# First stage reordered: input in quarters, one-hot ahead of the attention, no barrier after the stage

**Profiler page.** The page is one execution under the profiler, slowest core; times in us unless marked ns, Lnnn a source line. Parts: engine busy times, 40 slices in busy tenths (PEclk is TensorE's granted clock), DMA queues, the critical chain, the costliest instruction groups (busy, mean ns, idle before and its releaser), DMA issues.

```text
span 509.1 us, 8325 instructions
## 1 busy us (share of the span) xinstructions
PE 454.5 (89%) x2408; PEld 302.7 (59%) x2408; DVE 314.2 (62%) x1084; ACT 261.2 (51%) x669; POOL 196.6 (39%) x275
## 2 busy tenths in 40 slices
PE   1999868699879999998999989998979999999993
PEld 1675426376546676676766658864545566666562
DVE  5039584955847767877998963546553465422567
ACT  1454204455637676776887861117892247345112
POOL 1035903455848776754111000103831165221220
PEclk9999997789999999998999999999999999999998
DMA  8990108078860111001000009768211101110023
GB/s 287 192 250 1 43 0 196 3 114 119 114 109 18 26 43 42 2 2 42 3 2 0 1 3 345 274 218 297 73 32 31 32 30 44 52 43 21 23 79 107
DMA packets 35752, 42.15 MB, mean 83 GB/s; under 512 B 10144, under 2 KB 29728, under 8 KB 35200
## 3 DMA queue, kind: packets, MB, share of 16 engines
q1 hardware_dynamic: 34608, 38.64, 29.2%
q0 software_dynamic: 1104, 3.02, 1.7%
HBM read 27.22 MB, written 6.04 MB: 65 GB/s over the span
## 4 chain that ended last, share of the span: by engine, by line
PE 55%; DVE 15%; SPq 10%; ACT 8%; issue 7%; DMA 2%; POOL 1%; DVEq 1%; ACTq 0%; POOLq 0%
PE ps L1565 13%; PE ps L1579 7%; SPq L412 6%; PE ps L1494 5%; PE ps L1269 4%; SPq L401 4%; PE ps L233 3%; PE ps L226 3%; PE ps L1331 3%; PE ps L1477 3%; PE ps L1376 3%; PE ps L225 2%; DVE EXP L255 2%; PE ps L1286 2%; DVE R L246 2%
## 5 line engine op out<-in xcount | busy, mean ns | idle before, releaser
L269 POOL TENSOR_SCALAR MB<-MB,ri 128x128 f32<-128x128 f32 (+1 forms) x128 | 69.9, 559 | 53.9 <-DVE ri L261 53.4
L279 ACT ACTIVATE MB<-MB,mx 128x128 f32<-128x128 f32 (+1 forms) x128 | 57.1, 447 | 57.2 <-DVE mx L246 57.1
L246 DVE CUSTOM_DVE_ANT_0 MB<-ps,tables 128x128 f32<-128x128 f32 (+1 forms) x128 | 40.4, 353 | 29.5 <-PE ps L226 29.2
L1565 PE MATMUL ps<-EXP,rope_feat 128*128 x120 | 54.2, 594 | 0.2 <-issue 0.2
L279 ACT ACTIVATE R<-R,mx 128x128 f32<-128x128 f32 (+1 forms) x128 | 48.8, 446 | 9.8 <-DVE mx L246 9.6
L749 DVE TENSOR_TENSOR MB<-MB,ps 128x512 f32<-128x512 f32 x23 | 15.8, 687 | 56.6 <-ACT MB L1249 29.6
L1249 ACT ACTIVATE MB<-ps 128x512 f32<-128x512 f32 x23 | 13.7, 597 | 61.4 <-PE ps L1565 61.3
L255 DVE COPY EXP<-ps 128x384 f32<-128x384 f32 x80 | 43.7, 548 | 2.0 <-PE ps L233 2.0
L246 DVE CUSTOM_DVE_ANT_0 R<-ps,tables 128x128 f32<-128x128 f32 (+1 forms) x128 | 39.2, 353 | 4.4 <-PE ps L226 3.1
L1331 PE MATMUL ps<-EXP,y 128*128 128x512 f32 x64 | 35.7, 642 | 6.6 <-DVE q_tail L562 3.0
L902 POOL TENSOR_TENSOR rstd<-ve,half_neg 128x2 f32<-128x2 f32 (+1 forms) x9 | 7.8, 869 | 79.4 <-DVE ve L685 52.4
(11 more groups left out here) (258 smaller groups left out, 1053.9 us busy)
## 6 DMA issues: line engine op xcount, KB each, us to landing
EXP<-in_w_gu SPq DMA_DIRECT2D x8, 1024.0 KB, 11.3
R<-R SPq DMA_DIRECT2D x64, 64.0 KB, 2.0
EXP<-in_w_dn SPq DMA_DIRECT2D x8, 512.0 KB, 12.0
EXP<-in_w_nope SPq DMA_DIRECT2D x1, 2048.0 KB, 11.4
EXP<-in_w_o SPq DMA_DIRECT2D x1, 2048.0 KB, 14.2
EXP<-xn SPq DMA_DIRECT2D x16, 128.0 KB, 4.6
EXP<-EXP SPq DMA_DIRECT2D x16, 128.0 KB, 4.8
MB<-sorted_rows SPq DMA_DIRECT2D x15, 128.5 KB, 2.0
```

The costliest lines, as they stand in the source:

```text
L246: last = nc.vector.tensor_tensor_reduce(out=c.scr[l % c.scr_depth][:, lo:hi], in0=ps[:, c.banks[l % c.depth], lo:hi], in1=mask[:, lo:hi], ...
L269: last = nc.gpsimd.tensor_scalar(v[:, lo:hi], v[:, lo:hi], ri[:, at, k + q:k + q + 1], 1.0, ALU.mult, ALU.mult)
L279: last = nc.scalar.activation(c.prob[l % c.prob_depth][:, lo:hi], c.scr[l % c.scr_depth][:, lo:hi], ACT.Exp, bias=c.least(l, q), scale=-1. ...
L1565: last = mm_(ps[:, bank, :], rows(k), weight(m, k * 2 * FF + w * FF, FF), start=(k == 0), stop=(k == 1))
```

**Old kernel.**

- median of 3 runs: 514.59 us (512.63 to 515.12)
- profiled execution: 511.14 us, its span 509.1 us
- busy: PE, DVE, ACT, POOL: 454.5 us (89%), 314.2 us (62%), 261.2 us (51%), 196.6 us (39%)
- PE busy in 0 to 10, 10 to 15, 15 to 45 us: 0, 3.88, 30.00 us
- PE busy in 45 to 50, 50 to 55, 55 to 70 us: 4.84, 2.13, 15.00 us
- PE busy in 70 to 80, 80 to 100 us: 5.82 of 10, 15.17 of 20 us
- granted clock of PE, 0 to 70, 70 to 80, 80 to 100 us: 1.00, 0.76, 0.78
- first scores of the latent attention: 76.27 us

**Computes.**

```python
xn = layernorm(x)                                   # x: 4 x 256 x 256, 1024 rows
# latent attention
q = rmsnorm(xn @ wq_a.T, q_a_ln_w) @ wq_b.T         # 192 latents, then 16 heads of 128 + 64
ckv = xn @ wkv_a.T                                  # 64 latents + 64 for the rotary part
kv = rmsnorm(ckv[..., :64], kv_a_ln_w)
q_pe, k_pe = rope(q_pe), rope(ckv[..., 64:])
scores = (q_nope @ q_absorb @ kv.T + q_pe @ k_pe.T) * SCALE   # causal softmax
s = ((softmax(scores) @ kv) @ out_absorb.T) @ wo.T
# gated attention
gating = softmax(xn @ W_gate.T); indicator = one_hot(argmax(gating))
q, k, v = split(xn @ W_qkv.T)
k_shared = einsum('bth,bthd->btd', indicator, k)    # one head's key and value for each token
v_shared = einsum('bth,bthd->btd', indicator * max(gating), v)
g = silu(softmax(causal(q @ k_shared.T / 4)) @ v_shared)
x = x + s * g
# then a recurrent layer and a mixture of 8 experts over the same 1024 rows
```

**Modification.**

- x is loaded in four quarters of two tiles. Layer norm goes quarter by quarter, with four square roots of two columns on GpSimd in place of one of eight.
- TensorE turns tile t and then multiplies tile t-2 by the input weights; ScalarE's copies follow in that order.
- The one-hot is made as soon as the input product is copied, before the rotary keys. GpSimd multiplies tile by tile as keys and values come, with the staging of query weights in between.
- TensorE turns the query latents after six of the eight key-value tiles.
- The sums over the one-hot (`kred`), `vsh` and `krep` are made by VectorE ahead of the output weights' copies, not between the first attention units; `krep` has another place. The exponential of the gates runs ahead of the key-value copies.
- The rotated queries of head pair 0 are added before the four copies of the gated attention's queries, not after them.
- `phase_end(0)` is gone from all engines. TensorE waits for eight weight copies, and SP for `no_keys`.
- The later layer norms use the same helper functions, with the counts of their semaphores raised by 3.

```diff
-            for h in range(2):
-                load(f"s_x{h}", x_res[:, 4 * h:4 * h + 4, :], x_v[:, 4 * h:4 * h + 4, :])
+            for h in range(4):
+                load(f"s_x{h}", x_res[:, 2 * h:2 * h + 2, :], x_v[:, 2 * h:2 * h + 2, :])
...
             swap(0, 0)
             swap(0, 1)
-            phase_end(eng, 0)
...
+            eng.wait_ge(sem("s_kz"), 1)
             eng.dma_start(free_rows[:, :, 0:D], zeros.unsqueeze(1).broadcast_to([P, NBLK, D]))\
# VectorE
-            normalise(1, x_res, xn, "s_xn0", lambda t: dve.wait_ge(sem(f"s_x{t // 4}"), 16) if t % 4 == 0 else None)
+            for k in range(4):
+                dve.wait_ge(sem(f"s_x{k}"), 16)
+                variance(k, x_res)
+                if k >= 1:
+                    normed_rows(k - 1, k, "s_xn0")
+            normed_rows(3, 4, "s_xn0")
+            dve.wait_ge(sem("s_small"), SMALL)
+            dve.wait_ge(sem("s_praw"), NT)
+            link(nc.vector.tensor_copy(glog, praw[:, :, QL + KVL + ROPE:W_IN]))
...
+            tell(tt(oneh, io, bc(small[:, 7, :]), ALU.is_equal), "s_onehot")
...
+            dve.wait_ge(sem("s_gtmp"), 2 * NT)
+            for w in range(2):
+                link(nc.vector.tensor_reduce(kred[:, w], gtmp[w], X, ALU.add))
+            dve.wait_ge(sem("s_gexp"), 1)
+            link(nc.vector.tensor_reduce(small[:, 8, :], gsm, X, ALU.add))
+            link(nc.vector.reciprocal(small[:, 9, :], small[:, 8, :]))
+            tt(vsh[:, :, 0:HD], kred[:, 1], small[:, 9, :].unsqueeze(2).broadcast_to([P, NT, HD]), ALU.mult)
...
+            tell(last, "s_krep")
             output_weights(0)
             output_weights(1)
+            dve.wait_ge(sem("s_late"), LATE)
             sine(0, 0)
             sine(0, 1)
             output_weights(2)
             output_weights(3)
+            rotated_a(0)
+            rotated_b(0)
             for g in range(2):
                 for h in range(2):
                     dve.wait_ge(sem("s_QTp"), 2 * g + h + 1)
...
-            rotated_a(0)
-            rotated_b(0)
-            phase_end(dve, 0)
-            def gating(l):
...
# GpSimd
-            pool.wait_ge(sem("s_late"), LATE)
-            stage(0)
-            stage(1)
             pool.wait_ge(sem("s_onehot"), 1)
-            pool.wait_ge(sem("s_kvraw"), NT)
-            for w in range(2):
-                for t in range(NT):
+            for t in range(NT):
+                pool.wait_ge(sem("s_kvraw"), t + 1)
+                for w in range(2):
                     tt(gtmp[w][:, t], kvraw[:, t, w * D:(w + 1) * D].rearrange("p (h d) -> p d h", h=NH),
                        oneh[:, t, :].unsqueeze(1).broadcast_to([P, HD, NH]), ALU.mult).then_inc(sem("s_gtmp"), 1)
+                if t == 3:
+                    pool.wait_ge(sem("s_late"), LATE)
+                    stage(0)
+                if t == 5:
+                    stage(1)
             cosine(0, 0)
             cosine(0, 1)
-            phase_end(pool, 0)
# TensorE
+            pe.wait_ge(sem("s_ident"), 16)
+            for t in range(NT + 2):
+                if t < NT:
+                    rows_turned(t)
+                if t == 2:
+                    pe.wait_ge(sem("s_win"), 16)
+                if t >= 2:
+                    inputs(t - 2)
...
+            for t in range(NT - 2):
+                keys_values(t)
             pe.wait_ge(sem("s_wprep_sb"), 4)
             pe.wait_ge(sem("s_qs"), 1)
...
                 last.then_inc(sem("s_latT"), 1)
+            keys_values(NT - 2)
+            keys_values(NT - 1)
             pe.wait_ge(sem("s_kc"), 1)
...
-            phase_end(pe, 0)
+            pe.wait_ge(sem("s_wprep_sb"), 8)
```

More of the change, by code:

```diff
@@ L171, in recurrent_kernel @@
         oneh = MB[:, 4608:4736].rearrange("p (t h) -> p t h", h=NH)
-        krep = RB[:, 8192:9216].rearrange("p (t r d) -> p t r d", t=NT, r=8)
+        krep = RA[:, 5120:6144].rearrange("p (t r d) -> p t r d", t=NT, r=8)
         glog = oneh
@@ L464, in _ @@
             eng.wait_ge(sem("s_out"), 16 * len(LAST))
-        def layer_norm_stats(eng, link, src, wait=None):
-            for t in range(NT):
[L469 to L475, removed]
         @block.vector
@@ L488, in _, with variance @@
             tsc = nc.vector.tensor_scalar
[L490 to L496, removed]
+            def variance(k, src):
+                for t in (2 * k, 2 * k + 1):
+                    last = nc.vector.bn_stats(st[:, t, :], src[:, t, :])
+                link(last)
+                for t in (2 * k, 2 * k + 1):
+                    last = nc.vector.bn_aggr(mv[:, t, :], st[:, t, :])
+                link(last)
+                tsc(ve[:, 2 * k:2 * k + 2], mv[:, 2 * k:2 * k + 2, 1], 1e-5, None, ALU.add).then_inc(sem("s_var"), 1)
@@ L497, in normalise, with normed_rows @@
+            def normed_rows(k, roots, signal):
+                dve.wait_ge(sem("s_rstd"), roots)
+                for t in (2 * k, 2 * k + 1):
+                    tsc(xn[:, t, :], x_res[:, t, :], mv[:, t, 0:1], rstd[:, t:t + 1], ALU.subtract, ALU.mult)\
                         .then_inc(sem(signal), 1)
             nc.vector.memset(ones[:, :], 1.0).then_inc(sem("s_ones"), 1)
-            normalise(1, x_res, xn, "s_xn0", lambda t: dve.wait_ge(sem(f"s_x{t // 4}"), 16) if t % 4 == 0 else None)
+            for k in range(4):
[3 more added lines that the diff above has]
+                    normed_rows(k - 1, k, "s_xn0")
@@ new lines, in _ @@
+            normed_rows(3, 4, "s_xn0")
+            dve.wait_ge(sem("s_small"), SMALL)
+            dve.wait_ge(sem("s_praw"), NT)
+            link(nc.vector.tensor_copy(glog, praw[:, :, QL + KVL + ROPE:W_IN]))
+            gm = small[:, 6, :]
+            bc = lambda v: v.unsqueeze(2).broadcast_to([P, NT, NH])
+            io = iota[:, :].unsqueeze(1).broadcast_to([P, NT, NH])
+            link(nc.vector.tensor_reduce(gm, glog, X, ALU.max))
+            tt(gsm, glog, bc(gm), ALU.subtract).then_inc(sem("s_gsub"), 1)
@@ L503, in _ @@
+            link(tt(oneh, glog, bc(gm), ALU.is_equal))
+            link(nc.vector.scalar_tensor_tensor(oneh, oneh, -float(NH), io, ALU.mult, ALU.add))
+            link(nc.vector.tensor_reduce(small[:, 7, :], oneh, X, ALU.min))
+            link(tsc(small[:, 7, :], small[:, 7, :], float(NH), None, ALU.add))
+            tell(tt(oneh, io, bc(small[:, 7, :]), ALU.is_equal), "s_onehot")
             for k in range(2):
@@ L506, in _ @@
                                       ps[:, 4 + k, :].rearrange("p (n c) -> p n c", n=4)).then_inc(sem("s_wprep_sb"), 1)
+            dve.wait_ge(sem("s_sumsq"), NT)
+            tsc(small[:, 0, :], small[:, 2, :], 1.0 / QL, 1e-6, ALU.mult, ALU.add)
+            tsc(small[:, 1, :], small[:, 3, :], 1.0 / KVL, 1e-6, ALU.mult, ALU.add).then_inc(sem("s_ms"), 1)
             for k in range(2):
@@ L510, in _ @@
                                       ps[:, 6 + k, :].rearrange("p (n c) -> p n c", n=4)).then_inc(sem("s_wprep_sb"), 1)
[L512 to L516, removed]
             dve.wait_ge(sem("s_rms"), 1)
@@ L540, in _ @@
             tell(last, "s_kc")
[L542 to L553, removed]
             for k in range(2):
@@ L584, in rotated_b @@
                 tt(qh[n % 2][1][0:64, :], raw[0:64, :], rot[0:64, :], ALU.add).then_inc(sem("s_qB"), 1)
+            dve.wait_ge(sem("s_gtmp"), 2 * NT)
[5 more added lines that the diff above has]
+            tt(vsh[:, :, 0:HD], kred[:, 1], small[:, 9, :].unsqueeze(2).broadcast_to([P, NT, HD]), ALU.mult)
+            nc.vector.memset(vsh[:, :, HD:], 1.0)
+            link(nc.vector.tensor_copy(khi.bitcast(f32r), kred[:, 0]))
+            for q in range(8):
+                last = tt(krep[:, :, q, :], kred[:, 0], khi, ALU.subtract) if q // 2 % 2 else nc.vector.tensor_copy(krep[:, :, q, :], khi)
+            tell(last, "s_krep")
             output_weights(0)
             output_weights(1)
+            dve.wait_ge(sem("s_late"), LATE)
             sine(0, 0)
@@ L596, in _ @@
                     nc.vector.scalar_tensor_tensor(q_lo[:, g, v], bank, -FSCALE, q_hi[:, g, v], ALU.mult, ALU.subtract)
-            nc.vector.memset(vsh[:, :, HD:], 1.0)
-            rotated_a(0)
-            rotated_b(0)
-            phase_end(dve, 0)
-            def gating(l):
[L605 to L618, removed]
             for u in range(UNITS + 3):
@@ L627, in _ @@
                     dve_turned(dve, mla, u - 3, (u - 3) % mla.U, (u - 7) // 2 + 1 if u >= 7 else None)
-                if i == 0:
-                    gating(l)
                 if u in (2, 3):
@@ L678, in _ @@
                 tell(tt(x_res[:, v, :], x_res[:, v, :], y[:, v, :], ALU.add), "s_spr")
[L679 to L689, removed]
+                variance(k, x_res)
+                normed_rows(k, 5 + k, "s_xn1")
             def k_rows(h):
@@ L791, in normed @@
                 link(last)
-                dve.wait_ge(sem("s_rstd"), 7 + k)
+                dve.wait_ge(sem("s_rstd"), 10 + k)
                 for t in (2 * k, 2 * k + 1):
@@ L832, in piece @@
```

(55 more changed lines are left out.)

**Effect.** Run time went down by 3.1%.

| | before | after |
|---|---|---|
| median | 514.14 us (512.63 to 515.12, 4 runs) | 498.19 us (496.09 to 499.41, 4 runs) |
| profiled execution | 511.14 us, span 509.1 us | 499.41 us, span 497.3 us |
| PE busy in 5 to 10, 40 to 45, 45 to 50 us | 0, 5.00, 4.84 us | 2.72, 3.73, 2.54 us |
| granted clock of PE in 45 to 50, 50 to 55, 70 to 80 us | 1.00, 1.00, 0.76 | 0.69, 0.63, 1.00 |
| first scores, first maximum | 76.27, 78.07 us | 70.81, 72.35 us |

The ratio after to before is 0.9687, 95% interval 0.9645 to 0.973: 16.0 us by the medians, 13.9 to 18.3 us by the interval.

A forecast was written before the change was run, and what follows sets the result against it. It took TensorE's nearly unbroken work to the first queries, then the barrier and a VectorE-paced attention start, as the bounding chain. 7.5 + 4, less 1, gave 10.5 us: 504 us, range 499 to 509.

The forecast's parts named there:

- The input in quarters: At the kernel's start: first tile turned near 6.5 us, not 10.71 us; input product ends some 3.5 us earlier.
- The queries 6 us earlier, the wait for VectorE nearly gone: TensorE's first queries: the 3.04 us wait for query latents' copies nearly goes; start about 47 us, not 52.87 us.
- The first maximum 7.5 us earlier: Attention's start, barrier gone: VectorE's copies of gated queries end about 70.5 us; first maximum there, not at 78.07 us.
- The first units 4 us shorter: First to sixth unit's maximum: 15 to 16 us without the sums, not 19.4 us; another 4 us gained.
- The sums are free ahead of the attention: VectorE before the attention: two 2.27 us reductions and some 3 us of small sums fit, first maximum still about 70.5 us.
- The lead persists: After the first units: TensorE is nearly full, so the shift should persist, less what a low starting clock takes back.
- The microsecond that the sum took off for the clock: In the forecast's total: 1 us subtracted for a low clock at the start.
- The way to the other side: Before output weights' copies: moved sums wait for late GpSimd, hold up TensorE and rotated queries, clock falls longer; 515 us.

**Why the prediction was right on the side and short on the size.**

The forecast was faster by 10.5 us, 504 us in 499 to 509. Measured were 498.19 us, faster by 16.0 us (ratio 0.9687, 0.9645 to 0.973): the side was right, the size fell short and the time lies outside the range. It lies outside by 0.8 us, less than the spread of the runs: with the lead of 14.64 us of the profiled kernel at the sixth unit it would be 499.5 us (514.14 less 14.64), just inside. On which side of the bound it fell is chance; the size was short either way. The main cause of the measured gain is what left the first five units of the latent attention: the wait of VectorE for rotary halves whose swaps by DMA stood behind a 1920 KB store (and a 7.5 KB one ahead of it), and VectorE's sums over the gates' one-hot. From the first to the sixth unit's maximum it took 19.42 us before and 10.50 us after, 8.92 of the 14.64 us by which the profiled kernel leads there. With the two stores alone moved ahead of the barrier in the kernel before, the stretch took 14.97 us and the kernel 508.56 us against 513.36 us. With the sums alone put back in the changed kernel, the stretch took 14.31 us and the kernel 504.42 us. That makes 4.45 us for the stores and 3.81 us for the sums; 0.66 us are left for all else, the barrier's restart and TensorE's clock among it, which was 0.53 from 75 to 80 us before and 1.00 in the changed kernel.

Step by step:

- **The input in quarters: right at its own place, then lost in the profiled execution.** 3.5 us were forecast at the end of the input product, 4.37 us came (25.47 to 21.10 us). They did not reach the first units: with all tiles normed together again, and the rest of the change kept, the kernel took 499.04 us, ratio 0.9691, and its first maximum came at 72.32 us against 72.35 us. What took the lead was a low clock at the first queries (0.63 from 50 to 55 us, 1.00 with all tiles normed together). The kernel with the barrier back, which keeps the quarters, ran these queries at full clock too: against the one with all tiles normed together its lead of 3.19 us at TensorE's start was still 2.79 us at the end of the gated queries' products (68.16 against 70.95 us).
- **The queries 6 us earlier, the wait for VectorE nearly gone: wrong.** They came 2.90 us earlier (52.87 to 49.97 us). TensorE waited for VectorE 1.91 and 1.82 us, and not 3.04 us once. The step counted what went out of VectorE's way and not what came beside it. In the kernel before GpSimd ended its clearing and staging at 43.57 us, just behind the start of the rotary keys (42.91 us). Now its products run at the same time, and a two-input operation of 128x128 took 0.93 us in place of 0.28 us; VectorE's stretch there, from the scaled latents to the last rotary key, took 15.9 us in place of 9.7 us. With the products held back it took 8.5 us and the queries started at 44.90 us. The Trainium skill, page "SBUF — State Buffer", section "Who interferes with whom", says that a VectorE instruction with two SBUF inputs contends with a GpSimd instruction that reads SBUF, that the ports which they share are an exclusive lock, and that the order of issue decides who blocks. The trace agrees: 0.93 us is 0.28 us plus 0.65 us, less than one product, which alone takes 0.81 us (12.92 us for 16).
- **The first maximum 7.5 us earlier: too much.** It came 5.72 us earlier. TensorE's last product of the gated queries ended only 1.11 us earlier (72.09 to 70.98 us); the other 4.61 us came behind it, where the barrier and the two additions of rotated halves (1.22 us each) had stood. The barrier itself is some 1.2 us of that: put back with the stores ahead of it, it moved the first maximum from 72.35 to 73.82 us, of which 0.23 us stood already ahead of it, and the kernel took 499.32 us, ratio 0.9698. The moved additions account for 2.44 us by their durations; they were not tried alone.
- **The first units 4 us shorter: mis-sized by more than half, the step that failed the forecast.** They became 8.92 us shorter. The prediction named late swaps among what stood between the units, but counted the shorter stretch, 15 to 16 us, from the sums alone. For the sums its 4 us were right (3.81 us). The 3.50 us for which VectorE waited on the DMA stood in that same stretch of the trace and were put at nothing. With the two stores alone moved this term measured 4.45 us of the stretch and 4.8 us of the time. The Trainium skill, page "DMA: Bandwidth & Descriptors", section "Queues, rings and completion order", says that each of the 16 DMA engines takes the descriptors of one ring in order. The trace agrees: over the whole kernel before the swaps land in a median of 2.0 us. Behind the stores, on the same queue, they land in a median of 4.1 us, the first of them in 8.7 us, at 86.3 us, about when the large store lands as well (issued at 76.67 us, 9.9 us to landing).
- **The sums are free ahead of the attention: right.** VectorE had slack there while TensorE worked without a gap; with the sums between the units the first maximum came only 0.35 us earlier, and the time was 6.2 us more.
- **The lead persists: right for the most part.** It was 14.64 us at the sixth unit and 13.21 us at the 64th in the profiled executions, and 11.8 us at the end of the span (509.1 and 497.3 us). What went between the sixth and the 64th unit, went in a stretch at a clock of 0.50, that is 1.2 GHz (136 to 140 us); what went behind them was not followed. The microsecond that the sum took off for the clock is of that size, but the medians don't show it: 16.0 us.
- **The way to the other side did not come about.** The sums ended at 57.99 us and TensorE didn't wait for the copies behind them. With the products held back, and so the sums' start 3.6 us later, it did wait, 2.42 us.

**What to carry to other kernels.**

Look at what a barrier puts in order on the DMA queue, not only at what it makes wait: a large store that nobody needs soon, issued right ahead of small transfers that the next stage needs at once, costs more (4.8 us here, with a small store beside it) than the barrier (about 1.2 us). Sums on an engine that sets the pace later are best done where it has slack, but what runs beside it in SBUF then changes its durations, and a duration from the old trace no longer holds. A lead at the start of a stage counts only as far as it is followed to the wait that ends last: here 4.37 us became 2.90 us at the first queries, by waits for VectorE and a low clock, and 1.11 us at the end of the gated queries' products, by that clock. Where the sum of a stretch is made, every wait of its rows gets a term, those for the DMA too.

**What the runs showed of the hardware that was not expected.**

- VectorE's copy of 128x512, with one input, slowed beside GpSimd's products as well: 0.96 us in the changed kernel, 0.43 us with the products held back. GpSimd slowed too, 1.02 us for a product (8.18 us for 8) and 0.81 us alone.
- The same waits of TensorE were followed by different clocks. With waits of 1.92 and 2.37 us ahead of the first queries the granted clock stayed at 1.00 from 50 to 55 us with all tiles normed together, and was 0.66 there (a mean of stretches at 1.2 GHz and at 2.4 GHz) with the barrier back and the stores ahead of it. In the changed kernel, with waits of 1.91 and 1.82 us, it was 0.69 and 0.63 from 45 to 55 us. What makes the difference isn't shown by these runs.
- A wait for a DMA can grow when other work is taken away: VectorE waited 3.5 us for the swaps before, and 7.3 us with the barrier back and the sums gone, with the same stores ahead of them.
